# Layer norms of a four-stage tower: statistics by batch-norm instructions, one copy handed to ScalarE, and another order of GpSimd's steps

## The chip, the core and the metric

The kernel runs on one core of one Trainium2 chip. The metric is the device time of one execution in microseconds (us). The profile is one execution taken by the hardware profiler. Five engines work side by side, each through its own list of instructions in order: TensorE (PE, with its weight loads shown as PEld), VectorE (DVE), ScalarE (ACT), GpSimd (POOL) and SyncE (SP), which starts the DMAs. They meet only at semaphores: an instruction waits until a counter that other engines raise has reached a value.

## The reference, cut to what matters

32 sequences of 512 tokens, 64 features each. Four stages follow the embedding; each adds to the running `h` what it makes of the layer norm of `h`:

```python
def _layernorm(x, axis=-1, eps=1e-05):
    m = jnp.mean(x, axis=axis, keepdims=True)
    v = jnp.var(x, axis=axis, keepdims=True)
    return (x - m) / jnp.sqrt(v + eps)
...
h = _L0_tok_ref(x, token_W, pe)
h = h + _L0_attn_ref(_layernorm(h), Wq, Wk)             # softmax(q k / 8) x, per sequence
h = h + _L0_ffn_ref(_layernorm(h), route_id, ...)       # two routed 128x128 layers with relu
h = h + _L1_attn_ref(_layernorm(h), Wq, bq, ..., Wo, bo)
h = h + _L1_ffn_ref(_layernorm(h), Wg, bg, W1, b1, ...) # top 2 of 8 experts, gelu
```

## The kernel before

`H` holds all 32 sequences in SBUF, each as 128 partitions x 4 tiles x 64 features. After the embedding the kernel goes through the stages `a0` (attention), `f0` (routed FFN), `a1` (attention) and `f1` (mixture FFN). Each engine runs one loop over the 32 sequences per stage, written by hand, with a few first and last sequences unrolled (`sweep`: a loop over pairs; `sweep4`: over fours). Nothing reorders the instructions: the order is the order in which the code issues them. Each loop works on several sequences at once, `i` being the one in the middle of its stage.

A layer norm of one sequence goes from engine to engine. VectorE sums over the features (`norm_sum`, L636). GpSimd multiplies by -1/64 (L344) and adds the result to `H` (L350), which gives the centred `XC` (`norm_centre`). VectorE squares `XC` (L640), sums (L642) and adds eps (L644; `norm_squares`). GpSimd raises to the power -1/2 (L356) and then makes three tiles in `norm_scale`: `XN` = `XC` times the root (L363), the same once more into the high half of `XS`, rounded to fp32r (L368), and `XN` less that high half into the low half of `XS` (L371). TensorE turns `XS` (`turn`, L960), ScalarE copies the turned tile to `X2` (`evac_x`, L449). All of that runs ahead: in iteration `i` TensorE turns sequence `i+2`, GpSimd scales `i+3` and centres `i+4`, VectorE squares `i+4` and sums `i+5`. Past the last sequence of a stage the loops go on with the first ones of the next stage (`centre_on`, `scale_on`, `sum_on`, `squares_on`).

In an attention, TensorE works per sequence through: `spread_max` (L1026), which puts the four columns of negated row maxima `nmax` into a PSUM row by four matmuls with `nmax`, repeated to 128 columns, as the stationary operand; the projection of sequence `i+1` (L1002, L1003); `turn` of `i+2`; the scores (L1038, L1039) in four pieces, among them the scores for the maxima of `i+1` (L1013, four pieces) and `turn_back` of `i-1` (L985); last the values (L1047). VectorE makes the low part of the projection (L726), reduces the maxima of `i+1` (L732), finishes `i-1` (L739 to L743) between the second and third maximum, and does the statistics behind the fourth. ScalarE copies the output of `i-1` (L471), one row of the spread maxima (L492), the projection (L477), takes four exponentials (L499) and copies the next turned tile (L449).

In `f0`, TensorE does per sequence: `turn` of `i+2`, `enter0` of `i+1` (L1108, L1109), `leave0` of `i-2` (L1133), `turn_back` of `i-3` (L992), and the routed layers of `i-1` and `i` (L1124). VectorE adds the result of `i-3` to `H` (`add_back`, L794), sums (L636), makes `layer1` of `i-1` (L786), for which `leave0` in TensorE's next iteration waits, then the squares, then the expert weights of `i+1` (`experts_of`, L772).

During the embedding VectorE makes one-hot tiles (L629) that TensorE multiplies; from sequence `NORM` = 24 on, `first_norms` puts the statistics of the first sequences of `a0` between them, one sum and one square per two embedded sequences, and two more behind the 31st one-hot tile.

Of the kernel before, what the change touches and what calls it, by code (L numbers as in the profile page):

```python
# [26 lines left out]
P = 128  # L27
# [12 lines left out]
CENTRE, LOWER, FUSE, FUSED, NORM = 8, 15, 17, 20, 24  # L40
CONSTS = 8
# [31 lines left out]
class NormSignals:  # L73


    def __init__(self, sem, tag):
        self.xh_done = sem(f"{tag}_xh_done")
        self.sqsum_ready = sem(f"{tag}_sqsum_ready")
        self.sum_ready = sem(f"{tag}_sum_ready")
        self.xc_ready = sem(f"{tag}_xc_ready")  # L80
        self.sq_ready = sem(f"{tag}_sq_ready")
# [94 lines left out]
def tower_kernel(nc, tokens, route, pack, experts, out):  # L176
# [3 lines left out]
    with ExitStack() as ctx:  # L180
# [32 lines left out]
        ninv = sb("ninv", [P, NT])  # L213
# [16 lines left out]
        stat = sb("stat", [P, 2, 4, NT])  # L230
        var = sb("var", [P, NT])
        XC = sb("XC", [P, 2, NT, D])
        SQ = sb("SQ", [P, NT, D])
# [46 lines left out]
        mean_done, sigma_done, xn_done = sem("mean_done"), sem("sigma_done"), sem("xn_done")  # L280
# [46 lines left out]
        def _(pool):  # L327
# [3 lines left out]
            pl.memset(ninv[:, :], -1.0 / D).then_inc(consts_set, 1)  # L331
# [9 lines left out]
            def norm_centre(s, before, phase, i, par):  # L341

                pool.wait_ge(s.sum_ready, i + 1)
                pl.tensor_tensor(stat[:, par, 1, :], stat[:, par, 0, :], ninv[:, :], ALU.mult).then_inc(mean_done, 1)  # L344
                pool.wait_ge(mean_done, phase * NSEQ + i + 1)
                if not known(i) or i >= 2:
                    pool.wait_ge(s.var_ready, i - 1)
                elif before is not None:
                    pool.wait_ge(before.var_ready, NSEQ - 1 + i)
# [3 lines left out]
            def norm_scale(s, before, phase, i, par, lane):  # L353

                pool.wait_ge(s.var_ready, i + 1)
                pl.tensor_tensor(stat[:, par, 3, :], stat[:, par, 2, :], half[:, :], ALU.pow).then_inc(sigma_done, 1)  # L356
# [5 lines left out]
                scale = over(stat[:, par, 3, :], D - 1)  # L362
                pl.tensor_tensor(XN[:, lane, :, 1:D], XC[:, par, :, 1:D], scale, ALU.mult).then_inc(xn_done, 1)  # L363
                if not known(i) or i >= 2:
                    pool.wait_ge(s.xt_ready, i - 1)
                elif before is not None:
                    pool.wait_ge(before.xt_ready, NSEQ - 1 + i)
                pl.tensor_tensor(XS[:, par, :, 1:D], XC[:, par, :, 1:D], scale, ALU.mult).then_inc(s.xh_done, 1)  # L368
                pool.wait_ge(xn_done, phase * NSEQ + i + 1)
# [4 lines left out]
            def centre_on(s, before, after, phase, i, par):  # L374

                if has(i):
                    norm_centre(s, before, phase, i, par)
                elif after is not None:
                    norm_centre(after, s, phase + 1, i - NSEQ, par)

            def scale_on(s, before, after, phase, i, par, lane):
                if has(i):
                    norm_scale(s, before, phase, i, par, lane)
                elif after is not None:
                    norm_scale(after, s, phase + 1, i - NSEQ, par, lane)
# [21 lines left out]
        def _(act):  # L407
# [30 lines left out]
            for i in range(EARLY + HIGHS + 2, NSEQ - 2):  # L438
                embed(i)
# [907 lines left out]
```

## Time and profile before

| | us |
|---|---|
| median of 3 runs (lowest, highest) | 981.36 (980.45, 982.9) |
| the profiled execution | 982.62 |
| its span | 980.8 |
| TensorE busy | 917.0 (93%) |
| VectorE busy | 639.7 (65%) |
| ScalarE busy | 549.0 (56%) |
| GpSimd busy | 485.0 (49%) |
| GpSimd waiting at L344 for VectorE's sum L636 | 309.9 in 93 waits |

The chain that ended last lies 69% on TensorE, 12% on GpSimd, 10% on VectorE. Busy shares are means over five stretches that differ: the embedding until about 65 us, `a0` to about 297, `f0` to about 443, `a1` to about 669, `f1` to the end. So the profile is read stage by stage: in each, which engine's loop takes the whole of an iteration, and which wait stands at the head of TensorE's.

### The profile page before, as it was taken

Reading aid. Unit: us, or ns where it says so; the run is one execution under the profiler, and the core shown is the slowest. Engines: PE = TensorE matmul, PEld = TensorE weight load, DVE = VectorE, ACT = ScalarE, POOL = GpSimd, SP = SyncE. Lnnn points to the kernel's source line nnn. Section 1 sums busy time; section 2 is a strip of 40 time slices with the busy share of each in tenths; the row PEclk is TensorE's granted clock in tenths of the full one; section 3 lists DMA queues with packets and bytes.
Section 4 is the critical chain, followed back from the end, with each engine's and each line's share of the span. In section 5 each row is a group of like instructions: output and inputs, shape, how many; then the busy total and the mean of one; then the engine's idle time right before and its main releaser. Section 6 shows DMA issues by size and latency. Waiting matters only on the chain.

```text
span 980.8 us, 20932 instructions
## 1 busy us (share of the span) xinstructions
PE 917.0 (93%) x6198; PEld 647.7 (66%) x6198; DVE 639.7 (65%) x1842; ACT 549.0 (56%) x1067; POOL 485.0 (49%) x780
## 2 busy tenths in 40 slices
PE   4879999999998888888999999998999999999998
PEld 3657676767665555555666676766777777777775
DVE  5766877777777888886777878785434444344331
ACT  2325565665655555554656565655566566655664
POOL 0064455554558888992545454545443434434310
PEclk9979999999999999999999999999999999999999
DMA  4000000000001222210000000000000000000000
GB/s 98 2 2 1 2 0 0 0 0 0 1 2 46 64 54 60 58 44 1 1 1 0 0 0 0 1 1 2 12 17 11 16 16 11 16 11 16 17 12 22
DMA packets 18991, 15.10 MB, mean 15 GB/s; under 512 B 5762, under 2 KB 18946, under 8 KB 18946
## 3 DMA queue, kind: packets, MB, share of 16 engines
q1 hardware_dynamic: 18946, 14.52, 5.4%
q8 instruction: 26, 0.43, 0.2%
q14 instruction: 19, 0.16, 0.0%
HBM read 10.32 MB, written 4.19 MB: 15 GB/s over the span
## 4 chain that ended last, share of the span: by engine, by line
PE 69%; POOL 12%; DVE 10%; issue 7%; DMA 1%; POOLq 0%; ACT 0%; DVEq 0%; SPq 0%
PE bank L1215 12%; PE bank L1047 9%; PE bank L1195 7%; PE bank L1196 6%; PE bank L1013 5%; PE bank L960 5%; DVE nmax L732 4%; POOL stat L356 4%; PE bank L1038 4%; PE bank L1039 4%; PE bank L1026 3%; PE bank L985 2%; POOL XN L363 2%; POOL XS L368 2%; POOL XS L371 2%
## 5 line engine op out<-in xcount | busy, mean ns | idle before, releaser
L732 DVE TENSOR_REDUCE nmax<-bank 128x1 fp32r<-128x512 f32 x256 | 170.2, 686 | 47.5 <-PE bank L1013 47.2
L344 POOL TENSOR_TENSOR stat<-stat,ninv 128x4 f32<-128x4 f32 x128 | 30.5, 238 | 309.9 <-DVE stat L636 309.9
L356 POOL TENSOR_TENSOR stat<-stat,half 128x4 f32<-128x4 f32 x128 | 134.2, 1048 | 97.0 <-DVE stat L644 94.4
L499 ACT ACTIVATE PT<-bank 128x512 f32<-128x512 f32 x256 | 146.0, 596 | 60.7 <-PE bank L1039 55.5
L548 ACT ACTIVATE PT<-bank 128x512 f32<-128x512 f32 x256 | 132.5, 604 | 12.4 <-PE bank L1196 12.2
L1047 PE MATMUL bank<-PT,XN 128*64 128x256 f32 x1024 | 124.6, 385 | 0.0
L1215 PE MATMUL bank<-PT,W 128*64 128x256 f32 x1024 | 124.4, 385 | 0.0
L471 ACT ACTIVATE OT<-bank 128x256 f32<-128x256 f32 x96 | 36.8, 384 | 156.1 <-PE bank L1047 104.8
L449 ACT ACTIVATE X<-bank 128x512 fp32r<-128x512 f32 x128 | 76.2, 595 | 73.2 <-PE bank L960 73.2
L1013 PE MATMUL bank<-X,QH 128*128 128x512 f32 x256 | 108.3, 425 | 8.1 <-DVE nmax L732 1.4
L1038 PE MATMUL bank<-QH,X 128*128 128x512 f32 x256 | 112.8, 441 | 0.4 <-ACT Q L492 0.4
L1195 PE MATMUL bank<-X,WH 128*128 128x512 f32 x256 | 108.6, 424 | 0.8 <-ACT K L539 0.8
L1196 PE MATMUL bank<-K,WL 80*128 80x512 f32 x256 | 102.9, 402 | 0.0
L371 POOL TENSOR_TENSOR XS<-XN,XS 128x252 fp32r<-128x252 f32 x128 | 93.7, 732 | 18.3
L960 PE MATMUL bank<-W,XS 128*128 128x128 f32 x512 | 81.5, 282 | 22.4 <-POOL XS L371 22.4
L1039 PE MATMUL bank<-Q,X 128*128 128x512 f32 x256 | 101.1, 395 | 0.0
L1047 PEld LDWEIGHTS bank<-PT,XN 128*64 128x64 f32 x1024 | 67.8, 136 | 43.3 <-ACT PT L499 15.5
L960 PEld LDWEIGHTS bank<-W,XS 128*128 128x128 f32 x512 | 59.8, 142 | 55.3 <-POOL XS L371 24.1
L1215 PEld LDWEIGHTS bank<-PT,W 128*64 128x64 f32 x1024 | 68.1, 136 | 34.0 <-issue 5.0
L350 POOL TENSOR_TENSOR XC<-H,stat 128x256 f32<-128x256 f32 x128 | 79.0, 617 | 20.0 <-POOL stat L344 16.3
L363 POOL TENSOR_TENSOR XN<-XC,stat 128x252 f32<-128x252 f32 x128 | 77.6, 607 | 10.8 <-POOL stat L356 1.6
L794 DVE TENSOR_TENSOR H<-H,bank 128x256 f32 (+1 forms) x64 | 27.0, 421 | 84.6 <-PE bank L992 84.5
(138 smaller groups left out, 1646.6 us busy)
## 6 DMA issues: line engine op xcount, KB each, us to landing
WR<-experts SPq DMA_DIRECT2D x64, 129.0 KB, 2.0
out<-H SPq DMA_DIRECT2D x32, 128.0 KB, 1.7
W<-pack SPq DMA_DIRECT2D x5, 252.5 KB, 4.0
W<-pack SPq DMA_DIRECT2D x1, 251.5 KB, 4.7
W<-pack SPq DMA_DIRECT2D x1, 243.0 KB, 5.7
tk<-tokens SPq DMA_DIRECT2D x1, 64.0 KB, 4.5
route_sb<-route SPq DMA_DIRECT2D x1, 0.2 KB
```

What stands on the lines that cost most here:

```text
L356: pl.tensor_tensor(stat[:, par, 3, :], stat[:, par, 2, :], half[:, :], ALU.pow).then_inc(sigma_done, 1)
L499: sc_.activation(PT[:, par, kt, :], bank[4 + kt % 2][:, :], ACT.Exp, scale=SCALE).then_inc(s.e_ready, 1)
L548: sc_.activation(G[:, e, :], bank[UP[e % 4]][:, :], ACT.Gelu).then_inc(f1.gelu_ready, 1)
L732: v.tensor_reduce(nmax[:, par, t:t + 1], bank[2 + t % 2][:, :], axis=AX, op=ALU.max, negate=True).then_inc(s.max_ready, 1)
L960: last = nc.tensor.transpose(bank[0][:, t * P:(t + 1) * P], f32(XS[:, par, t, :]), w("ident"))
L1013: mm(bank[2 + t % 2][:, :], QH[:, par, t * P:(t + 1) * P], X2[:, par, :], start=True, stop=True).then_inc(s.s_ps, 1)
L1038: mm(o, X2[:, par, cols], QH[:, par, :], start=True, stop=False)
L1039: mm(o, X2[:, par, cols], Q2[:, par, :], start=False, stop=True).then_inc(s.st_ps, 1)
L1047: last = mm(bank[6][h * D:(h + 1) * D, 0:HALF], XN[:, lane, kt, :], PT[:, par, kt, h * HALF:(h + 1) * HALF], start=(kt == 0), stop=(kt == ...
L1195: mm(o, WH[:, a:a + HID], X2[:, par, :], start=True, stop=False)
L1196: mm(o, WL[0:D + 2 * NEXP1, a:a + HID], K2[0:D + 2 * NEXP1, par, :], start=False, stop=True)\
L1215: last = mm(bank[5 + par][h * D:(h + 1) * D, 0:HALF], w2[:, e, :], G[:, e, h * HALF:(h + 1) * HALF], start=False, stop=(e == NEXP1 - 1))
```

## The change

The statistics are taken from `H` itself, by VectorE alone: four `bn_stats` (one per tile of 64 features), and behind a wait four `bn_aggr`, which give mean and variance; a memset of eps and an add make variance + eps (`moments`, `moments_end`). The sum, GpSimd's mean, VectorE's square, its sum and the scaling by 1/64 go, and with them the trip from VectorE to GpSimd and back. In the attentions the block stands where squares and sum stood, behind the fourth maximum, but for sequence `i+5` at once. In `f0` it stands between `add_back` and `layer1`; before, only the sum stood there and the squares behind `layer1`. In `f1` the two halves stand where sum and squares stood.

GpSimd subtracts the mean (`centre`: the power, then `H` less the mean), multiplies once (`scale`) and makes the low part (`low`); the order in an iteration is `scale` of `i+3`, `centre` of `i+4`, `low` of `i+3`. The rounded high half of `XS` is now a ScalarE copy of `XN` (`round_high`): behind the second exponential in the attentions, behind `evac_x` in `f0`, between the two groups of four gelus in `f1`, and at three places around the end of the embedding. ScalarE's loops go over fours instead of pairs. `first_norms` starts at sequence 14 and takes one sequence in every three, five in all. In `spread_max`, `nmax` is no longer repeated to 128 columns: the stationary operand has one column, and one row of PSUM is written.

The diff, cut to its core:

```diff
-CENTRE, LOWER, FUSE, FUSED, NORM = 8, 15, 17, 20, 24
+CENTRE, LOWER, FUSE, FUSED, NORM = 8, 15, 17, 20, 14
...
-            def norm_centre(s, before, phase, i, par):
-                pool.wait_ge(s.sum_ready, i + 1)
-                pl.tensor_tensor(stat[:, par, 1, :], stat[:, par, 0, :], ninv[:, :], ALU.mult).then_inc(mean_done, 1)
...
-                pl.tensor_tensor(XC[:, par, :, :], hb(i), over(stat[:, par, 1, :], D), ALU.add)\
-                    .then_inc(s.xc_ready, 1)
...
-                pl.tensor_tensor(XS[:, par, :, 1:D], XC[:, par, :, 1:D], scale, ALU.mult).then_inc(s.xh_done, 1)
...
+            def centre(s, i, par):
                 pool.wait_ge(s.var_ready, i + 1)
+                pl.tensor_tensor(rstd[:, par, :], VE[:, par, :], half[:, :], ALU.pow).then_inc(sigma_done, 1)
+                pl.tensor_tensor(XC[:, par, :, 1:D], H[:, bass.ds(i, 1), :, 1:D].rearrange("p a t d -> p (a t) d"),
+                                 over(MV[:, par, :, 0], D - 1), ALU.subtract).then_inc(s.xc_ready, 1)
+            def scale(s, before, phase, i, par, lane):
                 pool.wait_ge(sigma_done, phase * NSEQ + i + 1)
+                pool.wait_ge(s.xc_ready, i + 1)
...
+                pl.tensor_tensor(XN[:, lane, :, 1:D], XC[:, par, :, 1:D], over(rstd[:, par, :], D - 1), ALU.mult)\
+                    .then_inc(xn_done, 1)
+            def low(s, i, par, lane):
                 pool.wait_ge(s.xh_done, i + 1)
                 pl.tensor_tensor(XS[:, par, :, D + 1:2 * D], XN[:, lane, :, 1:D], f32(XS[:, par, :, 1:D]),
                                  ALU.subtract).then_inc(s.xs_ready, 1)
...
+                    on(scale, s, before, after, phase, i + 3, 1 - par, ahead)
+                    on(lambda s_, b_, p_, i_: centre(s_, i_, par), s, before, after, phase, i + 4)
+                    on(lambda s_, b_, p_, i_: low(s_, i_, 1 - par, ahead), s, before, after, phase, i + 3)
...
+            def round_high(s, before, phase, i, par, lane):
+                act.wait_ge(xn_done, phase * NSEQ + i + 1)
+                if not known(i) or i >= 2:
+                    act.wait_ge(s.xt_ready, i - 1)
...
+                sc_.activation(XS[:, par, :, 1:D], XN[:, lane, :, 1:D], ACT.Copy).then_inc(s.xh_done, 1)
...
+            def moments(s, i, par):
+                for t in range(NT):
+                    ins = v.bn_stats(ST[:, par, t, :], H[:, bass.ds(i, 1), t, :].rearrange("p a d -> p (a d)"))
+                ins.then_inc(s.stats_ready, 1)
+            def moments_end(s, before, i, par):
+                dve.wait_ge(s.stats_ready, i + 1)
+                if not known(i) or i >= 2:
+                    dve.wait_ge(s.xc_ready, i - 1)
...
+                v.memset(VE[:, par, :], EPS)
+                for t in range(NT):
+                    ins = v.bn_aggr(MV[:, par, t, :], ST[:, par, t, :])
+                ins.then_inc(s.pair_ready, 1)
+                dve.wait_ge(s.pair_ready, i + 1)
+                v.tensor_tensor(VE[:, par, :], VE[:, par, :], MV[:, par, :, 1], ALU.add).then_inc(s.var_ready, 1)
...
-                sum_on(f0, a1, i + 5, 1 - par)
+                moments_on(f0, a1, i + 5, 1 - par)
+                moments_end_on(f0, a0, a1, i + 5, 1 - par)
                 if not known(i) or i >= 1:
                     layer1(i - 1, 1 - par)
-                squares_on(f0, a1, i + 4, par)
...
-                        last = mm(bank[7][:, t * P:(t + 1) * P], nmax[:, par, t:t + 1].to_broadcast([P, P]),
+                        last = mm(bank[7][0:1, t * P:(t + 1) * P], nmax[:, par, t:t + 1],
                                   IR[:, :], start=True, stop=True)
```

The order of the instructions moves at three places on which the text below rests. GpSimd, one iteration of `f0` (`stat<-stat,half` is the power; the operands name the tiles). Before:

```order
L344 TENSOR_TENSOR stat<-stat,ninv 128x4
L350 TENSOR_TENSOR XC<-H,stat 128x256
L356 TENSOR_TENSOR stat<-stat,half 128x4
L363 TENSOR_TENSOR XN<-XC,stat 128x4x63
L368 TENSOR_TENSOR XS<-XC,stat 128x4x63
L371 TENSOR_TENSOR XS<-XN,XS 128x4x63
```

GpSimd in `f0` now, from one multiplication to the next (`rstd` is the root, `MV` mean and variance):

```order
L354 TENSOR_TENSOR XN<-XC,rstd 128x4x63
L342 TENSOR_TENSOR rstd<-VE,half 128x4
L343 TENSOR_TENSOR XC<-H,MV 128x4x63
L360 TENSOR_TENSOR XS<-XN,XS 128x4x63
L354 TENSOR_TENSOR XN<-XC,rstd 128x4x63
```

Six instructions per sequence are now four, and the low part comes last, behind the power and the difference of the next sequence.

VectorE, one iteration of `f0`, before (`F<-bank,WC` is `layer1`, `WC<-WR,WS` is `experts_of`):

```order
L794 TENSOR_TENSOR H<-H,bank 128x256
L636 TENSOR_REDUCE stat<-H 128x4
L786 TENSOR_SCALAR F<-bank,WC 128x4x64 x2
L640 TENSOR_TENSOR SQ<-XC 128x256
L642 TENSOR_REDUCE var<-SQ 128x4
L644 TENSOR_SCALAR stat<-var 128x4
L772 TENSOR_TENSOR WC<-WR,WS 128x258 x2
```

VectorE in `f0` now:

```order
L805 TENSOR_TENSOR H<-H,bank 128x256
L647 BN_STATS ST<-H 128x6 x4
L656 MEMSET VE 128x4
L658 BN_AGGR MV<-ST 128x2 x4
L661 TENSOR_TENSOR VE<-VE,MV 128x4
L797 TENSOR_SCALAR F<-bank,WC 128x4x64 x2
L783 TENSOR_TENSOR WC<-WR,WS 128x258 x2
```

The whole of the statistics, ten instructions, now stands ahead of `layer1`, where one stood.

ScalarE, one iteration of an attention, before (`PT<-bank` are the exponentials, `Q<-bank` the row of maxima):

```order
L471 ACTIVATE OT<-bank 128x256
L492 ACTIVATE Q<-bank 1x512
L477 ACTIVATE QH<-bank 128x512
L499 ACTIVATE PT<-bank 128x512 x4
L449 ACTIVATE X<-bank 128x512
```

ScalarE in an attention now:

```order
L475 ACTIVATE OT<-bank 128x256
L497 ACTIVATE Q<-bank 1x512
L481 ACTIVATE QH<-bank 128x512
L504 ACTIVATE PT<-bank 128x512 x2
L402 ACTIVATE XS<-XN 128x4x63
L504 ACTIVATE PT<-bank 128x512 x2
L453 ACTIVATE X<-bank 128x512
```

The copy into `XS` stands between the second and the third exponential.

## Rows read from the trace of the kernel before

**Rows 1.** Windows view: stretch, length, busy us (count) by engine, granted clock, DMA share, GB/s.
```profile
65.25:80.20 14.95, 13.72 (x53) 9.07 (x50) 7.64 (x14) 5.64 (x10) 3.61 (x6) 0.61 0.00 1
...
300.00:385.00 85.00, 70.66 (x371) 46.63 (x370) 71.78 (x168) 45.83 (x96) 75.97 (x114) 1.00 0.23 59
...
680.00:970.00 290.00, 289.43 (x1973) 209.52 (x1973) 116.34 (x668) 174.78 (x341) 103.45 (x166) 1.00 0.04 14
```

**Rows 2.** Timeline, TensorE, attention: start us, length us, line, tiles, shape, count.
```profile
80.19 0.66 PE L1026 MATMUL bank<-IR,nmax 128*128 128x128 f32 x4
...
143.70 0.66 PE L1026 MATMUL bank<-IR,nmax 128*128 128x128 f32 x4
```

**Rows 3.** Timeline, TensorE, second FFN.
```profile
744.82 0.51 PE L1172 MATMUL bank<-GHL,X 128*128 128x16 f32 x4
...
749.37 0.40 PE L1179 MATMUL bank<-IB,MK 128*128 128x128 bf16 x4
```

**Rows 4.** Timeline, ScalarE, one attention sequence; in brackets the idle time ahead and its releaser.
```profile
136.71 0.38 ACT L471 ACTIVATE OT<-bank 128x256 f32<-128x256 f32 x1 [1.62 <-PE bank L1047]
137.31 0.59 ACT L492 ACTIVATE Q<-bank 1x512 fp32r<-1x512 f32 x1 [0.21 <-PE bank L1026]
...
140.32 1.28 ACT L499 ACTIVATE PT<-bank 128x512 f32<-128x512 f32 x2 [0.51 <-PE bank L1039]
```

**Rows 5.** Timeline, TensorE, one sequence of the first FFN.
```profile
346.52 0.66 PE L960 MATMUL bank<-W,XS 128*128 128x128 f32 x4 [0.67 <-POOL XS L371]
...
347.58 0.65 PE L1133 MATMUL bank<-F,W 128*64 128x256 f32 x4
348.16 0.44 PE L992 MATMUL bank<-W,OT 128*128 128x128 f32 x2
348.44 1.89 PE L1124 MATMUL bank<-F,WC 128*128 128x256 f32 x8
```

**Rows 6.** Timeline, GpSimd, the same sequence.
```profile
346.42 0.38 POOL L344 TENSOR_TENSOR stat<-stat,ninv 128x4 f32<-128x4 f32 x1
346.98 0.61 POOL L350 TENSOR_TENSOR XC<-H,stat 128x256 f32<-128x256 f32 x1 [0.18 <-POOL stat L344]
...
349.47 0.61 POOL L368 TENSOR_TENSOR XS<-XC,stat 128x252 fp32r<-128x252 f32 x1
350.22 0.72 POOL L371 TENSOR_TENSOR XS<-XN,XS 128x252 fp32r<-128x252 f32 x1
```

**Rows 7.** Timeline, VectorE, first FFN.
```profile
348.75 0.42 DVE L794 TENSOR_TENSOR H<-H,bank 128x256 f32 x1 [0.47 <-PE bank L992]
349.09 0.41 DVE L636 TENSOR_REDUCE stat<-H 128x4 f32 x1
349.50 0.88 DVE L786 TENSOR_SCALAR F<-bank,WC 128x256 f32<-128x256 f32 x2
350.30 0.92 DVE L640 TENSOR_TENSOR SQ<-XC 128x256 f32<-128x256 f32 x1
```

**Rows 8.** Timeline, VectorE, attention.
```profile
136.47 0.42 DVE L640 TENSOR_TENSOR SQ<-XC 128x256 f32<-128x256 f32 x1
...
138.45 0.69 DVE L726 TENSOR_TENSOR Q<-bank,QH 128x512 fp32r<-128x512 f32 x1 [0.52 <-ACT QH L477]
```

**Rows 9.** Timeline, TensorE, end of the embedding and the first sequences of both attentions.
```profile
63.98 0.34 PE L928 MATMUL bank<-T,OH 128*128 128x64 bf16 x3 [4.04 <-DVE OH L629]
...
70.89 1.12 PE L1026 MATMUL bank<-IR,nmax 128*128 128x128 f32 x4 [0.78 <-DVE nmax L732]
...
448.61 0.90 PE L1026 MATMUL bank<-IR,nmax 128*128 128x128 f32 x4 [0.79 <-DVE nmax L732]
...
456.92 0.66 PE L1026 MATMUL bank<-IR,nmax 128*128 128x128 f32 x4
```

**Rows 10.** Timeline, VectorE, second FFN: four small instructions.
```profile
746.18 0.36 DVE L833 MAX8 top<-g 128x8 f32<-128x8 f32 x4
```

**Rows 11.** Groups by line: count, busy us, mean ns of one, idle us before.
```profile
L644 DVE TENSOR_SCALAR stat<-var 128x4 f32<-128x4 f32 x128 | 27.2, 212 | 4.4
```

More of the change, by code:

```diff
@@ L372, in norm_scale, with on @@
                                  ALU.subtract).then_inc(s.xs_ready, 1)
[L374 removed]
+            def on(step, s, before, after, phase, i, *rest):
                 if has(i):
[L377 removed]
+                    step(s, before, phase, i, *rest)
                 elif after is not None:
[L379 to L385, printed above, removed]
+                    step(after, s, phase + 1, i - NSEQ, *rest)
             def norms(s, before, after, phase):
                 def body(i, par, lane):
[L389 to L390 removed]
+                    ahead = (lane + 3) % 4
+                    on(scale, s, before, after, phase, i + 3, 1 - par, ahead)
+                    on(lambda s_, b_, p_, i_: centre(s_, i_, par), s, before, after, phase, i + 4)
+                    on(lambda s_, b_, p_, i_: low(s_, i_, 1 - par, ahead), s, before, after, phase, i + 3)
                 sweep4(pool, body)
[L395 removed]
+            centre(a0, 0, 0)
             for i in range(3):
[L397 to L398 removed]
+                scale(a0, None, 0, i, i % 2, i)
+                centre(a0, i + 1, 1 - i % 2)
+                low(a0, i, i % 2, i)
             norms(a0, None, f0, 0)
@@ L408, in _, with high_on @@
             sc_ = nc.scalar
+            def round_high(s, before, phase, i, par, lane):
+                act.wait_ge(xn_done, phase * NSEQ + i + 1)
+                if not known(i) or i >= 2:
+                    act.wait_ge(s.xt_ready, i - 1)
+                elif before is not None:
+                    act.wait_ge(before.xt_ready, NSEQ - 1 + i)
+                sc_.activation(XS[:, par, :, 1:D], XN[:, lane, :, 1:D], ACT.Copy).then_inc(s.xh_done, 1)
+            def high_on(s, before, after, phase, i, par, lane):
+                if has(i):
+                    round_high(s, before, phase, i, par, lane)
+                elif after is not None:
+                    round_high(after, s, phase + 1, i - NSEQ, par, lane)
             def embed(i):
@@ L439, in _ @@
                 embed(i)
+                if i >= NORM + 5 and (i - NORM - 5) % 3 == 0 and i <= NORM + 8:
+                    j = (i - NORM - 5) // 3
+                    round_high(a0, None, 0, j, j % 2, j)
             def evac_x(s, i, par):
@@ L500, in body @@
                                        scale=SCALE).then_inc(s.e_ready, 1)
+                        if kt == 1:
+                            high_on(s, before, after, layer * 2, i + 3, 1 - par, (lane + 3) % 4)
                     evac_x_on(s, after, i + 2, par)
-                sweep(act, body)
+                sweep4(act, body)
                 meanwhile()
@@ L755, in body @@
                         maxima(i + 1, 1 - par, range(2, NT))
-                    squares_on(s, after, i + 4, par)
-                    sum_on(s, after, i + 5, 1 - par)
+                    moments_on(s, after, i + 5, 1 - par)
+                    moments_end_on(s, before, after, i + 5, 1 - par)
                 sweep(dve, body)
```

97 lines of the change are left out of this document (33 added, 64 removed).

## The prediction

> **What bounds the kernel now.** I read the windows by stage first, since the five stretches have different limits. In `f1` TensorE is busy 289.43 of 290 us [rows 1]: nothing that the change does on the other engines can shorten it, and it is left out of the sum. In `f0` TensorE is busy 70.66 of 85 us and GpSimd 75.97 with 114 instructions, six per sequence, so 19 sequences in 85 us, 4.47 us each [rows 1]. Then the timeline of one `f0` sequence. TensorE's iteration begins with the turn L960, which has waited 0.67 us for GpSimd's low part (L371) [rows 5]; GpSimd's own list runs from 346.42 to 350.22 + 0.72, 4.52 us with no wait but one of 0.18 for itself [rows 6]. So GpSimd's list bounds `f0`. What comes next is TensorE: from the turn at 346.52 to the modelled end of the routed layers, 348.44 + 1.89, are 3.81 us [rows 5].
>
> In the attentions, nine sequences lie between the spreads at 80.19 and 143.70: 7.06 us each [rows 2]. There no engine has its list full, but TensorE's order is a ring: spread, ScalarE's copy of the row (it idles 0.21 us until the spread ends [rows 4]), scores, maxima on VectorE, values, next spread. Whatever shortens the spread shortens the ring. GpSimd is no part of it.
>
> At the start of `a0`, TensorE idles 4.04 us for a one-hot tile, because VectorE is at the statistics of the first sequences, and then runs 65 to 80 us at a mean granted clock of 0.61, between the levels 2.4 and 1.2 GHz [rows 9, 1].
>
> **The change part by part.** *GpSimd in `f0`.* The mean goes, 346.42 to 346.98 with its own wait, 0.56 us; the second multiplication goes, 349.47 to 350.22, 0.75 us [rows 6]. That leaves 4.47 - 1.31 = 3.16 us of list per sequence, below TensorE's 3.81. It now waits for ScalarE's copy before the low part, but the power and the difference of the next sequence stand ahead of that and fill the time. The new round is turn, `evac_x`, copy, low part, turn: the turn 0.66 [rows 5], a ScalarE copy of 128x512 about 0.59 and one of 128x252 about 0.38 [rows 4], the low part 0.72 [rows 6], some 0.3 for four hand-overs (my estimate), 2.65 us in all, and it has 3.81.
>
> *VectorE in `f0`.* This is the part to watch, because the whole of the statistics, call it M, now stands ahead of `layer1`, and `leave0` in TensorE's next iteration waits for that. The round: `turn_back` starts 348.16, `add_back` 348.75: 0.59. `add_back` to the next instruction: 0.34. Then M. Then `layer1`, 349.50 to 350.30: 0.80. About 0.1 to TensorE (estimate), and from `leave0` to `turn_back` 347.58 to 348.16: 0.58 [rows 5, 7]. Together 2.41 + M per sequence.
>
> M is not in the trace. Four instructions on 8 elements take 0.36 us [rows 10]: 0.09 each. A sum of 256 elements takes 0.41 us [rows 7], an instruction on four 0.212 [rows 11]: 0.8 ns per element, so 64 elements add 0.05. So `bn_stats` 4 x 0.14, `bn_aggr` 4 x 0.09, memset 0.1, add 0.21: M = 1.23, say 1.25. Bounds: all eight at 0.09 and 0.2 for the rest, 0.9; all eight at 0.212 and 0.3 for the rest, 2.0. The round is then 3.66 us, bounds 3.31 and 4.41. At 1.25 TensorE's 3.81 is still the longer. I take 3.85, a gain of 0.62 in 4.47, over 30 sequences (the first ones fill the pipe): **18.6 us**. Bounds: 4.41 gives 2; 3.64, if TensorE's next turn starts under the modelled tail of 0.17, gives 25.
>
> Squares go from VectorE as well. In `f0` the square took 0.92 us beside GpSimd's work [rows 7], in the attention, with GpSimd idle, 0.42 [rows 8]. The Trainium skill, "SBUF — State Buffer", § Who interferes with whom, says that a VectorE instruction with two SBUF inputs and a GpSimd instruction that reads SBUF block each other whole, and reductions never; the two rows agree. By that rule the new statistics read free of GpSimd, all but the last add, which has two SBUF inputs; what it would do if it met GpSimd is the first rival.
>
> *The one-column spread.* Four matmuls with a full stationary operand and 128 moved columns take 0.66 us [rows 2]. Four with a full fp32r operand and only 16 columns still take 0.51; four bf16 ones with 128 columns, whose loads are lighter, take 0.40 [rows 3]. So the loads set the pace, and taking them away gives up to 0.66 - 0.40 = 0.26. I take 0.20 per sequence, because the full load of the projection's operand comes right behind and now shows. ScalarE follows at once: its idle 0.21 ahead of the row's copy is what lets it start earlier by that much [rows 4]. Lower bound 0. Over 62 sequences of the two attentions: **12.4 us**, bounds 0 and 16. The Trainium skill, "TensorE: Matmul & The Clock Gate", § LDWEIGHTS, makes the load proportional to the columns; the rows agree. By its § Back-to-back issue gap, 81 ns per matmul of 128 columns in a stream of pairs, the gain would be some 0.02 per sequence smaller, an estimate from that page.
>
> *ScalarE's copy.* It costs about 0.38 us, as L471 on 256 elements does, in the attentions ahead of the third exponential, where ScalarE idles 0.51 [rows 4]. Nothing, if `XN` is there: GpSimd multiplies `i+3` as soon as the values of `i-1` are done, that is at the spread, and the copy's place is three copies and two exponentials later. Queued behind that wait are the third and fourth exponential and so the values; were `XN` late by more than 0.1, each sequence would pay for it. In `f1` it stands in front of the second four gelus, where TensorE is several matmuls from needing them.
>
> *VectorE in the attentions.* The old block runs from 136.47 to about 137.93, 0.52 ahead of 138.45 [rows 8]: 1.46 us. M = 1.25 in its place costs nothing; up to 1.46 + 0.52 it is hidden by the wait for the projection's copy.
>
> *The start.* The same amount of statistics, 5 x 1.25 = 6.3 us, is spread over sequences 14 to 26 and no longer waits for GpSimd. The stall of 4.04 us [rows 9] goes, but blocks that now stand earlier delay one-hot tiles too; I take 1.7, bounds 0 and 4.04. The first sequence of `a0` takes 80.19 - 70.89 = 9.30 us, at the low clock behind that stall; that of `a1`, with no such stall, 456.92 - 448.61 = 8.31 [rows 9, 2]. I take 1.0 for this and 0.7 for the three or so microseconds ahead of it, bounds 0 and 3. Together **3.4 us**, bounds 0 and 7.
>
> *The sum* against the profiled execution of 982.62 us (span 980.80, 1.82 outside it): 18.6 + 12.4 + 3.4 = 34.4, so a span of 946.4 and an execution of 948.2. The median of the runs is 1.26 below the profiled one: 947.
>
> **The rivals.** *First: VectorE takes over `f0`.* M is nearer 2, through dearer instructions or because the add is held by a GpSimd instruction of 0.61 to 0.72 [rows 6]: 1.25 + 0.7 = 1.95. The round is 4.36, `f0` gains 3.3, the start about 1: with 12.4 that makes 16.7, **965**. For it: three rounds of wait inside M. Against: GpSimd stands waiting for that very add when it comes, if the phases are as I think.
>
> *Second: the spread gains nothing*, because the moved columns or the fp32r type set its pace after all, or the ring waits elsewhere (the maximum ahead of the spread). 12.4 goes: **959**. Against it is the row of 16 columns.
>
> *Third, slower: the new statistics cost far more.* The place is the same. `f0` breaks even at M = 2.06; in the attentions VectorE has 0.52 us before the projection's low part is late, and a little more in its waits for scores. At M = 2.7: `f0` 30 x 0.64 = +19; in the attentions 0.72 beyond the hidden 1.98 per sequence, of which I leave half, 62 x 0.36 = +22, in place of -12; start +4. That is some 45 more: **1026**. It decides from M about 2.4, where what `f0` loses outweighs what spread and start still give. For that each of the eight would have to cost 0.27, three times the small instructions that I see and more than the 0.212 of the dearest row.
>
> **How the numbers follow.** Forecast 947: 0.65. First rival 0.17, second 0.11, third 0.04; the last 0.03 is for both of the first two at once, about 976. The range runs from 936 (the upper bounds of `f0` and half of those of the other two) to 967, beyond the first rival. A measurement tells about 0.3% (3 us) from no change; all cases but the third lie farther on the fast side, so faster 0.94, and of the third's 0.04 with some room for what I don't see: same 0.02, slower 0.04.
>
> **What would show it.** Right: in `f0` the turn's wait for GpSimd is gone or short, the distance between turns is 3.8 to 3.9, and `bn_stats` and `bn_aggr` show means of about 0.1 to 0.2 us; the four spread matmuls take 0.45 or less and spreads lie 6.85 apart; ScalarE shows no wait at the copy in the attentions; the 4.04 stall is gone. Wrong: TensorE waits in `f0` at `leave0` for VectorE (first rival); spreads still 7.05 apart (second); ScalarE waiting at the copy for GpSimd, or TensorE less than full in `f1`, would break what I cost at nothing.

## The result and the profile after

The changed kernel takes 935.67 us (median of 4, 934.51 to 936.95) against 980.9 us (978.98 to 982.9) of the kernel before on the same chip: a ratio of 0.9539, 95% interval [0.9513, 0.9565]. The profiled execution took 936.95 us with a span of 935.1; before it was 982.62 and 980.8. So the direction was right and the size was not: 45.7 us of span between the two profiled executions where 34.4 had been forecast (45.2 between the medians), and a time 0.3 us below the lower end of the range.

The windows view gives the stages again, with the columns of [rows 1]: the stretch, its length, busy time (count) of PE, PEld, DVE, ACT and POOL, granted clock, DMA share, GB/s.

```profile
65.00:80.00 15.00, 13.11 (x68) 8.98 (x67) 8.58 (x22) 7.98 (x17) 4.80 (x7) 0.89 0.01 2
80.00:284.00 204.00, 200.54 (x1264) 139.59 (x1263) 158.05 (x542) 135.96 (x273) 88.36 (x121) 1.00 0.00 1
300.00:385.00 85.00, 83.52 (x458) 59.02 (x457) 76.52 (x343) 56.73 (x138) 74.88 (x92) 1.00 0.27 70
640.00:930.00 290.00, 290.00 (x1992) 209.71 (x1988) 109.10 (x801) 181.84 (x368) 79.01 (x109) 1.00 0.04 14
```

In `f0` GpSimd's 114 instructions in 85 us have become 92, four per sequence, so 23 sequences where there were 19, and TensorE is now busy 83.52 of 85. In `f1` it is full, as before. In `a0` it is busy 200.54 of 204. The clock behind the embedding is 0.89 where it was 0.61.

I laid the 45.7 out by milestones of TensorE, the first and last spreads of each attention and the turns of `f0` (us, from the span's start):

| stretch | before | after | gain | forecast |
|---|---|---|---|---|
| to the first spread, and `a0`'s first sequence | 70.89 + 9.30 | 69.26 + 7.88 | 3.05 | 3.4 |
| `a0` and `a1`, 30 distances between spreads each | 211.52 + 211.23 | 202.78 + 203.25 | 16.7 | 12.4 |
| `f0`, 31 distances between turns | 136.91 | 112.54 | 24.4 | 18.6 |
| into and out of `f0`, `a1`'s first sequence | 28.3 | 29.6 | -1.3 | 0 |
| from `a1`'s last spread to the end | 312.65 | 309.81 | 2.8 | 0 |

The spread, on TensorE's timeline in an attention (start, length, line, tiles, shape, count); these rows answer [rows 2].

```profile
138.02 0.40 PE L1037 MATMUL bank<-IR,nmax 128*1 128x128 f32 x4
138.26 0.44 PE L1013 MATMUL bank<-X,AH 128*128 128x512 f32 x1
```

The four matmuls take 0.40 us instead of 0.66, and the projection (L1013) starts 0.24 behind the spread, before 0.50; spreads lie 6.76 us apart in `a0` and 6.78 in `a1`, on the mean.

In `f0`, one sequence on TensorE, in answer to [rows 5], and VectorE's from one `add_back` (L805) to the next, in answer to [rows 7].

```profile
332.94 0.60 PE L971 MATMUL bank<-W,XS 128*128 128x128 f32 x4
...
333.61 0.40 PE L1120 MATMUL bank<-X,WL 128*128 128x512 f32 x1
334.06 0.65 PE L1144 MATMUL bank<-F,W 128*64 128x256 f32 x4
...
334.93 1.89 PE L1135 MATMUL bank<-F,WC 128*128 128x256 f32 x8
336.65 0.60 PE L971 MATMUL bank<-W,XS 128*128 128x128 f32 x4
```

```profile
331.57 0.41 DVE L805 TENSOR_TENSOR H<-H,bank 128x256 f32 x1
331.90 0.59 DVE L647 BATCH_NORM_STATS2 ST<-H 128x6 f32 x4
332.64 0.06 DVE L656 MEMSET VE<- 128x4 f32 x1 [0.15 <-DVE ST L647]
332.64 0.38 DVE L658 BATCH_NORM_AGGREGATE MV<-ST 128x2 f32<-128x6 f32 x4
333.06 0.17 DVE L661 TENSOR_TENSOR VE<-VE,MV 128x4 f32<-128x4 f32 x1
333.14 0.87 DVE L797 TENSOR_SCALAR F<-bank,WC 128x256 f32<-128x256 f32 x2
334.25 1.18 DVE L783 TENSOR_TENSOR WC<-WR,WS 128x258 f32<-128x258 f32 x2 [0.24 <-DVE F L797]
335.36 0.41 DVE L805 TENSOR_TENSOR H<-H,bank 128x256 f32 x1
```

The turn (L971) no longer waits for GpSimd. Turns are 3.71 and 3.74 us apart in alternation. The next turn starts 1.72 behind the routed layers (334.93 to 336.65), under the last 0.17 of their modelled 1.89. VectorE goes from one `add_back` to the next in 3.79 and 3.66 us in alternation, and it waits only for its own results, 0.15 in every other sequence and 0.24. (The waits view puts half of the 0.24s down to ScalarE's L530, whose end falls within 0.03 us of `layer1`'s. By the code that wait asks for the L530 of the sequence before, long done.) TensorE waits for VectorE: its `leave0` (L1144) starts 0.45 and 0.48 behind L1120, and in 300 to 390 us the waits view has

```profile
PEld bank L1144 <- DVE F L797: 6.6, 14, 0.5
```

(us in total, times, longest), the loads of `leave0` behind VectorE's `layer1`. The other 11 loads idle there 5.5 us without a named wait, and even where the wait for `layer1` is gone (`e4_end_behind`, below) 25 loads idle 9.1; so the starts count more here than this row. The statistics block M is 331.90 to 333.14, 1.24 us here and 1.12 in the next sequence, as sized.

Two theories were open after this. For the attentions: the 0.28 us per sequence are the spread's own load, or partly come from the statistics. For `f0`: TensorE is the bound at 3.72, as the prediction had it at 3.85, or VectorE is.

### The profile page after: what moved, and what is told of

Same layout as the page of the kernel before. It is cut to its first block, busy times and chain, and to the rows that moved or that the text cites. A ratio compares the mean times of both kernels' runs of the same rounds, so it can differ in the third digit from the quotient of the medians.

```text
span 935.1 us, 21847 instructions
## 1 busy us (share of the span) xinstructions
PE 891.6 (95%) x6198; PEld 631.5 (68%) x6198; DVE 603.8 (65%) x2610; ACT 576.6 (62%) x1195; POOL 384.1 (41%) x523
## 4 chain that ended last, share of the span: by engine, by line
PE 83%; DVE 12%; issue 2%; ACT 1%; DMA 1%; DVEq 0%; POOL 0%; SPq 0%; ACTq 0%
PE bank L1226 13%; PE bank L1058 13%; PE bank L1206 7%; PE bank L1024 7%; PE bank L1207 6%; PE bank L971 5%; DVE nmax L743 5%; PE bank L1049 5%; PE bank L1050 5%; PE bank L1135 4%; PE bank L996 3%; PE bank L1037 2%; PE bank L1013 2%; PE bank L1014 2%; PE bank L1003 2%
## 5 line engine op out<-in xcount | busy, mean ns | idle before, releaser
L360 POOL TENSOR_TENSOR XS<-XN,XS 128x252 fp32r<-128x252 f32 x128 | 98.0, 765 | 211.6 <-ACT XS L402 211.6
L342 POOL TENSOR_TENSOR rstd<-VE,half 128x4 f32<-128x4 f32 x128 | 129.2, 1009 | 119.6 <-DVE VE L661 119.6
L354 POOL TENSOR_TENSOR XN<-XC,rstd 128x252 f32<-128x252 f32 x128 | 78.3, 612 | 183.9 <-PE bank L1058 183.7
L343 POOL TENSOR_TENSOR XC<-H,MV 128x252 f32<-128x252 f32 x128 | 85.1, 665 | 0.0
L836 DVE TENSOR_REDUCE g<-bank 128x32 f32<-128x64 f32 x32 | 7.2, 224 | 118.0 <-PE bank L1183 118.0
L971 PE MATMUL bank<-W,XS 128*128 128x128 f32 x512 | 79.3, 277 | 0.8 <-POOL XS L360 0.8
L647 DVE BATCH_NORM_STATS2 ST<-H 128x6 f32 (+1 forms) x512 | 77.4, 210 | 3.8 <-DVE top L849 1.7
L1024 PEld LDWEIGHTS bank<-X,QH 128*128 128x128 f32 x256 | 48.5, 190 | 45.0 <-DVE nmax L743 36.0
```

The costliest lines, as they stand in the source:

```text
L342: pl.tensor_tensor(rstd[:, par, :], VE[:, par, :], half[:, :], ALU.pow).then_inc(sigma_done, 1)
L971: last = nc.tensor.transpose(bank[0][:, t * P:(t + 1) * P], f32(XS[:, par, t, :]), w("ident"))
L1024: mm(bank[2 + t % 2][:, :], QH[:, par, t * P:(t + 1) * P], X2[:, par, :], start=True, stop=True).then_inc(s.s_ps, 1)
```

## Experiments

**The spread alone, and everything but the spread.** To the kernel before (`e1_spread_only`) the one edit is added, from the changed kernel (`e2_full_spread`) it is taken away:

```diff
-    last = mm(bank[7][:, t * P:(t + 1) * P], nmax[:, par, t:t + 1].to_broadcast([P, P]),
+    last = mm(bank[7][0:1, t * P:(t + 1) * P], nmax[:, par, t:t + 1],
```

> The kernel before with the one-column spread alone. Theory (the spread is worth its own 0.27 us per sequence, whatever the statistics do): the interval from spread to projection falls from 0.50 to 0.235, spreads lie 6.78 to 6.80 apart, 62 x 0.27 = 16.7 us, about 964. The turns of f0 stay 4.47 apart and the stall of 4.04 in the embedding stays. Rival (part of the attentions' gain comes from the new statistics, because VectorE and GpSimd meet less): spreads 6.85 or more apart, the time 968 or more. The entry of f1 (last spread of a1 to the second turn's iteration, 18.16 before, 16.17 after): if the lower clock there hangs on the statistics it stays near 18, if on the spread it falls to about 16.2.

> The changed kernel with the row maxima repeated to 128 columns again. Theory (independent parts): the spread alone is lost, spreads 7.02 to 7.04 apart, 936 + 16.7 = 952.4; f0 keeps its turns 3.72 apart and the start its gain. Rival (statistics give part of the attentions' gain): spreads 6.9 to 6.95 apart, 945 to 948. At the entry of f1 the same question as in the run with the spread alone, from the other side.

Alone, it gave a quarter of what I expected: 978.24 us, ratio 0.9958 [0.9942, 0.9975], spreads 6.99 apart. Without it the changed kernel takes 953.86 us, ratio 0.9712 [0.9695, 0.9728], spreads 7.02 and 7.04 apart. Apart the two give 0.42% and 2.88%, together 4.61%; the missing 1.31%, some 13 us of 980.9, comes only with both. The second run came out as the theory had it, 7.02 to 7.04, but the first did not, and so the theory of independent parts fell. Its rival was on the right side but too mild. The statistics alone bring the attentions hardly anything either.

The profile of the run with the spread alone says where it went. TensorE itself, in the windows of 90 to 270 us (columns of [rows 1]), before and with the spread alone:

```profile
90.00:270.00 180.00, 176.99 (x1073) 124.73 (x1073) 141.26 (x307) 108.76 (x204) 94.36 (x154) 1.00 0.00 0
```

```profile
90.00:270.00 180.00, 172.19 (x1082) 118.57 (x1080) 148.28 (x310) 109.39 (x206) 93.79 (x153) 1.00 0.00 0
```

Before, TensorE was busy 176.99 of 180 us: its own list filled the attention. With a shorter spread it is busy 172.19 and waits. What it waits for begins with VectorE's add to `H`. By groups (count, busy us, mean ns, idle us ahead), from 90 to 270 us, before, with the spread alone, and in the changed kernel:

```profile
L743 DVE TENSOR_TENSOR H<-H,ON 128x256 f32 (+1 forms) x26 | 11.7, 449 | 3.3
```

```profile
L743 DVE TENSOR_TENSOR H<-H,ON 128x256 f32 (+1 forms) x26 | 17.7, 682 | 3.3
```

```profile
L754 DVE TENSOR_TENSOR H<-H,ON 128x256 f32 (+1 forms) x26 | 11.1, 425 | 3.3
```

Then, with the spread alone, the timeline of GpSimd and of VectorE at that add, and the wait of the spread (80 to 290 us):

```profile
140.20 0.73 POOL L371 TENSOR_TENSOR XS<-XN,XS 128x252 fp32r<-128x252 f32 x1
```

```profile
140.44 0.77 DVE L743 TENSOR_TENSOR H<-H,ON 128x256 f32 x1
141.13 1.27 DVE L732 TENSOR_REDUCE nmax<-bank 128x1 fp32r<-128x512 f32 x2
```

```profile
PE bank L1026 <- DVE nmax L732: 4.5, 19, 0.3
```

GpSimd's low part runs from 140.20 to 140.93, and the add, issued at 140.44, takes 0.77 instead of 0.43. The third and fourth maximum stand behind the add on VectorE, and the spread waits for the fourth, 19 times. In the kernel before, the add came 0.27 us later behind the spread (5.34 us against 5.07, medians of 90 to 270 us), and the low part at the same distance (4.76 in both), so that the add met only its last piece. The Trainium skill, "SBUF — State Buffer", § Who interferes with whom, has it that a VectorE instruction with two SBUF inputs and a GpSimd instruction that reads SBUF block each other; these rows agree, with 0.23 us on the mean of the add against before.

So the attention has two rounds, and the longer counts: TensorE's own list with the full spread, 7.02 to 7.05, and one through the held add and the last maximum, 6.99. To test it I moved GpSimd's work, with and without the one-column spread.

**GpSimd's order in the old kernel.** Old statistics, old second multiplication; two calls change places in GpSimd's loop, with the one-column spread (`e7_order_and_spread`) and without (`e7_order_only`).

```diff
-    centre_on(s, before, after, phase, i + 4, par)
     scale_on(s, before, after, phase, i + 3, 1 - par, (lane + 3) % 4)
+    centre_on(s, before, after, phase, i + 4, par)
```

> The kernel before, old statistics and all, with the one-column spread and with the order of two calls in GpSimd's loop changed: scale_on of i+3 ahead of centre_on of i+4, so that GpSimd's low part lies behind the spread and no longer beside VectorE's add to H. Theory (in the run with the spread alone the add to H took 0.68 us instead of 0.45 because it met GpSimd's low part, and the last maximum and the spread waited for it): the add falls to 0.42 to 0.45, spreads lie 6.76 to 6.80 apart, the two attentions lose 62 x 0.27 = 17 us against before; f0 is read apart, since the order changes there too; with f0 as before some 965. Rival (it is the new statistics' shorter block on VectorE, or the missing trip to GpSimd, that made the spread pay): spreads stay near 6.99, some 978.

> The kernel before with the changed order on GpSimd alone, the spread still over 128 columns. Theory (two rounds, the longer one counts; the round over the full spread is 7.02 to 7.05): the add to H at 0.42 to 0.45, spreads 7.02 to 7.05 apart, attentions as before; the difference to the run with the spread is 62 x 0.26 = 16 us. Rival (the order alone gives the gain, the spread nothing): spreads at 6.8.

The distance between spreads, mean of `a0` in us (before 7.05):

| | spread over 128 columns | over one |
|---|---|---|
| old order on GpSimd | 7.05 | 6.99 |
| old statistics, changed order | 7.02 | 6.78 |
| changed kernel | 7.02 | 6.76 |

With the old statistics and the other order the spread gives its full 0.25. With both edits the low part ends 0.9 us ahead of the add:

```profile
151.82 0.73 POOL L371 TENSOR_TENSOR XS<-XN,XS 128x252 fp32r<-128x252 f32 x1
...
153.46 0.43 DVE L743 TENSOR_TENSOR H<-H,ON 128x256 f32 x1
```

So what the attentions needed from the change beside the spread was GpSimd out of the way of one add, not cheaper statistics. The times, 999.15 us, ratio 1.0162 [1.012, 1.0203], and 1015.1, 1.0349 [1.0323, 1.0376], are above `before`, not below it (my 965 took `f0` as before): in `f0` the order costs more than it gives in the attentions, turns 5.54 apart. There VectorE's square waits for the difference that now stands last on GpSimd, and GpSimd's power for the square (waits view, 290 to 440 us):

```profile
DVE SQ L640 <- POOL XC L350: 57.9, 27, 2.4
...
POOL stat L356 <- DVE stat L644: 33.5, 28, 1.2
```

With statistics from `H` alone that loop through VectorE does not exist, and that is why the changed kernel can have this order in both stages.

**How many columns.** The changed kernel with `nmax` repeated to 64 columns (`e2_half_spread`; `bank[7][0:64, ...]`, `to_broadcast([P, 64])`).

> The changed kernel with the row maxima repeated to 64 columns. Theory (the load of the stationary operand costs in proportion to its columns, and four such loads set the pace): the interval from spread to projection is half way between 0.235 (1 column) and 0.50 (128), about 0.37, spreads 6.89 apart, about 944. Rival (the load is hidden up to some width): near 0.235 and 936, or near 0.50 and 952.

One run, 940.98 us, spreads 6.81 and 6.83 apart. The timelines with 64 and with 128 columns (the latter of `e2_full_spread`):

```profile
132.01 0.45 PE L1037 MATMUL bank<-IR,nmax 128*64 128x128 f32 x4
132.30 0.45 PE L1013 MATMUL bank<-X,AH 128*128 128x512 f32 x1
```

```profile
133.12 0.66 PE L1037 MATMUL bank<-IR,nmax 128*128 128x128 f32 x4
133.62 0.44 PE L1013 MATMUL bank<-X,AH 128*128 128x512 f32 x1
```

From spread to projection: 0.24 us with one column, 0.29 with 64, 0.50 with 128. Neither of my two. The load's own record grows evenly: median 82, 135 and 189 ns. The Trainium skill, "TensorE: Matmul & The Clock Gate", § LDWEIGHTS, gives a load in ns as its columns divided by 1.2; 64 columns more would cost some 53 ns, an estimate from that page. The trace agrees in the growth, 53 and 54 ns, but has a constant part of some 80 besides. Four loads grow by 0.21 us per 64 columns. Of the first 64, 0.05 shows in the interval, of the second 64 all of it: so some of a load seems to lie behind the matmuls of 128 moved columns, up to a width between the two; at which width is not shown.

**VectorE's list in `f0`, longer.** The changed kernel with the four `bn_stats` of `f0` done twice, the extra four into a tile that nothing reads (`e3_stats_twice`).

```diff
+    for t in range(NT):
+        v.bn_stats(ST2[:, par, t, :], H[:, bass.ds(i, 1), t, :].rearrange("p a d -> p (a d)"))
     for t in range(NT):
         ins = v.bn_stats(ST[:, par, t, :], ...)
```

> The changed kernel with the four bn_stats of f0 done twice, the extra four into a tile that nobody reads: VectorE's list and its round over layer1 grow by 0.5 to 0.6 us per sequence in f0 alone. Theory (VectorE holds f0 at 3.72 with no slack worth the name): turns 4.2 to 4.3 apart, 30 x 0.55 = 16 us more, 952. Rival (TensorE is the bound and VectorE has some slack s): the turns grow by 0.55 - s; at s = 0.2 they are 4.07 apart and the time 946.

951.66 us, ratio 0.9695 [0.9664, 0.9725]; turns 4.21 and 4.24 apart, 0.50 more than 3.72. The whole addition arrives at TensorE (four `bn_stats` more take VectorE 0.51): VectorE has no slack in `f0`.

**And shorter for TensorE.** The second half of `f0`'s statistics behind `layer1` (`e4_end_behind`).

```diff
     moments_on(f0, a1, i + 5, 1 - par)
-    moments_end_on(f0, a0, a1, i + 5, 1 - par)
     if not known(i) or i >= 1:
         layer1(i - 1, 1 - par)
+    moments_end_on(f0, a0, a1, i + 5, 1 - par)
```

> The changed kernel with the second half of f0's statistics (bn_aggr, memset, add) moved behind layer1; the first half stays ahead of it. Theory (VectorE holds f0 now, through the round over layer1 and through its own two waits for results): leave0's wait for layer1 goes, turns 3.64 to 3.67 apart instead of 3.72, and the last leave0s of the stage start 0.5 sooner: 2 to 3 us, 932.5 to 933.5. Rival 1 (TensorE itself is the bound at 3.72): no change, 935 to 936.5. Rival 2 (GpSimd gets variance + eps 0.5 us later and its low part becomes late for the turn): turns 3.8 or more, 938 or more.

932.52 us, ratio 0.9489 [0.9474, 0.9505]. Turns are 3.58 to 3.59 apart, below even what the theory gave. The windows row of 300 to 385 us, and TensorE and VectorE from it:

```profile
300.00:385.00 85.00, 85.00 (x476) 60.63 (x475) 69.58 (x356) 59.21 (x144) 73.16 (x95) 1.00 0.29 73
```

```profile
331.84 0.60 PE L971 MATMUL bank<-W,XS 128*128 128x128 f32 x4
...
332.51 0.40 PE L1120 MATMUL bank<-X,WL 128*128 128x512 f32 x1
332.84 0.65 PE L1144 MATMUL bank<-F,W 128*64 128x256 f32 x4
...
335.43 0.60 PE L971 MATMUL bank<-W,XS 128*128 128x128 f32 x4
```

```profile
332.70 0.77 DVE L783 TENSOR_TENSOR WC<-WR,WS 128x258 f32<-128x258 f32 x2
334.01 0.42 DVE L805 TENSOR_TENSOR H<-H,bank 128x256 f32 x1 [0.54 <-PE bank L1003]
```

`leave0` starts 0.33 behind L1120, where it was 0.45 and 0.48. TensorE is busy all of the 85 us, so 3.59 is its own list, and VectorE now waits 0.54 for it. VectorE's list shrank because its two waits for itself are covered, and because the expert weights (L783) take 0.77 where they took 1.18 beside GpSimd's difference and low part. Rival 2 has nothing in the trace: the turn shows no wait.

**The copy back on GpSimd.** The changed kernel with the high half of `XS` as a second multiplication on GpSimd, and no copy on ScalarE (`e5_gpsimd_high`).

```diff
     pl.tensor_tensor(XN[:, lane, :, 1:D], XC[:, par, :, 1:D], over(rstd[:, par, :], D - 1), ALU.mult)...
+    pl.tensor_tensor(XS[:, par, :, 1:D], XC[:, par, :, 1:D], over(rstd[:, par, :], D - 1), ALU.mult)...
```

> The changed kernel with the rounded high half made by GpSimd again (a second multiplication on GpSimd, no copy on ScalarE); everything else as changed. Theory (GpSimd's list bounds f0 again: 3.34 us of the changed kernel plus 0.75 to 0.9): turns 4.1 to 4.25 apart, f0 12 to 16 us longer, attentions and f1 as in the changed kernel: 948 to 952. Rival (what freed f0 was the mean and the round trip to VectorE, and the second multiplication fits in): turns 3.8 or less, under 939.

942.91 us, ratio 0.96 [0.9584, 0.9617], between the two. GpSimd's list in `f0` shows no wait (first fence), and VectorE's add of variance and eps lies beside its new multiplication L360 (second); below that, a row of the waits view of 300 to 390 us:

```profile
343.82 0.87 POOL L343 TENSOR_TENSOR XC<-H,MV 128x252 f32<-128x252 f32 x1
344.65 0.90 POOL L367 TENSOR_TENSOR XS<-XN,XS 128x252 fp32r<-128x252 f32 x1
345.51 0.60 POOL L354 TENSOR_TENSOR XN<-XC,rstd 128x252 f32<-128x252 f32 x1
346.08 0.60 POOL L360 TENSOR_TENSOR XS<-XC,rstd 128x252 fp32r<-128x252 f32 x1
346.78 1.01 POOL L342 TENSOR_TENSOR rstd<-VE,half 128x4 f32<-128x4 f32 x1
347.75 0.87 POOL L343 TENSOR_TENSOR XC<-H,MV 128x252 f32<-128x252 f32 x1
```

```profile
346.27 0.42 DVE L664 TENSOR_TENSOR VE<-VE,MV 128x4 f32<-128x4 f32 x1
```

```profile
PE bank L1147 <- DVE F L800: 6.0, 21, 0.4
```

GpSimd's list takes 3.93 us per sequence, turns lie 3.86 and 4.01 apart, and the extra instruction costs 0.6 to 0.7 from start to start, not 0.75 to 0.9. But TensorE doesn't wait at the turn for GpSimd, as it did before the change (0.2 us in all); it waits at `leave0` (L1147) for VectorE's `layer1`. VectorE's list is full as well: its add L664 takes 0.37 on the mean where it took 0.16 in the changed kernel, ends when GpSimd's multiplication ends (346.69 and 346.68), and the power follows it at 346.78. So the extra instruction costs both lists, and which of the two sets the pace is not separated here; that GpSimd alone is the bound again, as the theory has it, is not shown. The attentions are unchanged at 6.76. Of the 0.75 us by which `f0`'s turns came together, the statistics, with the order that they allow, gave some 0.53 (4.47 to 3.94) and the copy on ScalarE 0.22, some 7 us in all.

**The start.** The changed kernel with the first statistics from sequence 19 on (`e6_norm19`; `NORM` 14 to 19).

> The changed kernel with the first statistics from sequence 19 on instead of 14. Theory (the start gains because the statistics no longer wait for GpSimd, not by their place): the first spread within 0.5 us of 69.26, the time 935 to 937. Rival (the place matters: the blocks now lie nearer the end of the embedding and TensorE waits for the late ones): the first spread at 70.3 or later, 937 to 938.

933.65 us, ratio 0.9494 [0.9467, 0.9521]; the first spread at 66.24, 3.0 us earlier. Place matters, and the other way than my rival had it. The changed kernel's longest stall among the one-hot products, with what VectorE does ahead of it:

```profile
50.35 0.34 PE L939 MATMUL bank<-T,OH 128*128 128x64 bf16 x3 [3.21 <-DVE OH L638]
```

```profile
46.88 1.22 DVE L687 TENSOR_TENSOR WS<-WS,W 128x128 f32<-128x128 f32 x2
...
48.42 0.59 DVE L647 BATCH_NORM_STATS2 ST<-H 128x6 f32<-128x64 f32 x4
...
49.54 1.41 DVE L638 TENSOR_SCALAR OH<-bank,W 128x512 bf16<-128x512 f32 x2
```

The third block falls on sequence 20, right behind the products of the weights (L681 to L690, from 45.69), so TensorE waits for a one-hot tile behind both. And the products themselves take longer: L687 lies beside GpSimd's steps for an earlier block (46.62 to 47.95) and takes 1.22 us. From 19 on no block falls there, L687 takes 0.49 with GpSimd idle, and that stall is 0.82 us:

```profile
48.66 0.26 PE L939 MATMUL bank<-T,OH 128*128 128x64 bf16 x3 [0.82 <-DVE OH L638]
```

**Both edits together** (`e8_best`: `e4_end_behind` with `NORM` 19).

> The changed kernel with two edits that helped alone: the second half of f0's statistics behind layer1, and the first statistics from sequence 19 on, clear of the products at sequence 20. Theory (the two lie in different stages and add up): turns of f0 3.585 apart, first spread near 66.2, 935.7 - 3.1 - 2.0 = 930.6. Rival (the gain at the start is given back later by a colder clock or a wait): 932 to 933.

928.86 us (median of 5, 927.29 to 933.7), ratio 0.946 [0.9436, 0.9485]: the median is below those of both kernels, though the intervals overlap. In the milestones the two gains stand side by side, turns 3.58 to 3.59 apart and the first spread at 66.13: they add up. The profiled execution is the slowest of the five, 933.7 us; in it some 4 us are given back behind `a1` at a lower clock, as the rival had it (below).

## Where the prediction was right and where not

The step that failed is the sum, in two of its terms and in one that it put at nothing: `f0` at 3.85 us per sequence because TensorE's list was read as 3.81, where 3.59 is its list and VectorE's 3.72 the bound; the spread at 0.20, where 0.26 fell away; and the second FFN at 0, where 2.8 us went. `f0` and the attentions came out near or beyond the upper ends that the prediction gave them (25 and 16). In the attentions the mechanism was wrong in part as well. The range's lower end doesn't quite follow from its words either: `f0` at its upper bound and the other two half way to theirs give 937, and with half of those two bounds 945.

**What bounds the kernel.** Right for `f0` before: GpSimd's list. Wrong on the attentions: "There no engine has its list full" doesn't fit the windows, where TensorE is busy 176.99 of 180 us, and neither does "Whatever shortens the spread shortens the ring. GpSimd is no part of it." GpSimd was part of a second round, 0.06 us behind the first, and the spread alone ran into it. That the changed kernel moved GpSimd's low part out of the way was luck: the prediction gave the new order no part in the attentions.

**`f0`, 18.6 us forecast, 24.4 measured.** M was right (1.25 for 1.12 to 1.24), in part by luck: a wait of 0.15 was not in it, and the last add holds `layer1` back by 0.08 where 0.21 was taken. Two things in the step were off. TensorE's own list was put at 3.81, with the modelled tail of its last matmuls counted in; without a wait it is 3.59. The prediction knew the 0.17 of that tail, left it in, and the true figure was lower than even its bound of 3.64. And VectorE was summed only as a round through `leave0`, 2.41 + M = 3.66, never as a list: add, M, `layer1`, its own waits and the expert weights make 3.72, and that became the bound. The first rival, VectorE takes over `f0`, came true in kind, but at 3.72 us per sequence, not at its 4.36.

**The spread, 12.4 forecast, 16.7 measured in the attentions.** The load's price was under-sized: from spread to projection 0.26 fell away, the upper bound, where 0.20 was taken; the full load of the projection's operand behind it cost nothing of that. And it was booked as the spread's own, while 0.06 is all that it gives without the change on GpSimd. The second rival, "the ring waits elsewhere (the maximum ahead of the spread)", came true for the old kernel as soon as its spread was shortened. The rows that the prediction calls in agreement with a load proportional to its columns hold no load of another width; the runs above have one. Nor were the 81 ns per matmul met that the prediction cites: four with one column start the projection 0.24 us behind them, 60 ns each.

**The start, 3.4 forecast, 3.05 measured.** The stall of 4.04 went and a new one of 3.21 came, from a block that stands right behind other work of VectorE. The clock behind it is higher, and `a0`'s first sequence 1.42 shorter where 1.0 was taken; to the first spread 1.63 were gained where 2.4 were taken. That the sum is near is luck.

**Costs put at nothing.** ScalarE's copy waits for nothing in sum (128 copies, mean 414 ns, no idle time ahead); the wait that I feared stands on GpSimd, which can bear it (L360 behind L402, 211.6 us in all). VectorE's block in the attentions is hidden, as said. The stage borders were forgotten: the last turns of `f0` run without `enter0`, and there `leave0` waits 0.44 and 0.66 for a `layer1` that stands behind M. From the last turn to `a1`'s first spread are 12.63 us before and 13.94 after, and 12.66 in `e4_end_behind`, where those two waits are gone: that is where the -1.3 comes from.

**The second FFN, 0 forecast, 2.8 measured.** Of it 2.0 lies in the 18 us behind `a1`'s last spread; the other 0.8 I did not trace. The granted clock there, 9 to 13 us behind that spread, in the kernel before, the changed one and `e8_best`:

```profile
677.15:681.15 4.00, 3.81 (x12) 3.06 (x12) 0.00 (x0) 3.34 (x6) 1.08 (x2) 0.57 0.00 0
```

```profile
634.29:638.29 4.00, 4.00 (x20) 3.35 (x20) 1.59 (x13) 3.99 (x8) 0.61 (x1) 1.00 0.00 0
```

```profile
627.12:631.12 4.00, 4.00 (x12) 3.23 (x13) 0.00 (x0) 3.16 (x5) 0.00 (x0) 0.50 0.00 0
```

The kernel before falls to the lower level (1.2 GHz) here after a stretch with gaps, while VectorE chooses the experts; the changed kernel does not, after gaps as large (TensorE busy 2.30 and 2.26 of the 4 us ahead). But the spread alone and the changed kernel without it both stay at 1.00 too, and `e8_best` falls although `e4_end_behind` and `e6_norm19`, with the same instructions at this place, do not; `e5_gpsimd_high` and the two runs with the changed order fall too (0.58, 0.50, 0.72). In the profiled execution of `e8_best` the way from the last spread to the end is 313.8 us, against 309.8 in `e4_end_behind`. And the five executions of `e8_best` go from 927.29 us at a mean granted clock of 0.996 to 933.7, the profiled one, at 0.985, with the same instructions. So the 2.0 may belong to the executions that were profiled and not to the change; this is no effect of any one part that I could show, and its cause stays open.

The terms close the gap: `f0` 5.8, attentions 4.3, second FFN 2.8, less 0.3 at the start and 1.3 at the borders, make 11.3, which is 45.7 - 34.4. Of the 5.8, 3.9 are 30 times the 0.13 between 3.85 and 3.72; the rest is a 31st distance (0.75) and, for the most part, the first five of the stage, which shrank by 0.7 more than five times 0.75.

## What to carry to other kernels

Where two rounds are nearly equal, the price of an edit isn't its own: look for the wait that is next, and for an engine off the path whose work slides into it when the period shrinks. For an engine that is to take on work, sum its whole list with its waits for its own results, not only the round in which someone waits for it. A block of work put between others is best kept off the places where the same engine already has a long one.

## What the runs showed of the hardware

- Four `bn_stats` of 64 elements take 0.59 us on the timeline, 0.50 when four more are put in (`e3_stats_twice`), though each record is 210 ns long; four `bn_aggr` 0.38. They took 0.59 with GpSimd idle (48.42 in the embedding) and beside its low part (331.90) alike.
- The same add of 128x256 took 0.43 us clear of GpSimd and 0.68 on the mean beside its low part; the add of 4 elements behind `bn_aggr` has a mean of 163 ns in `a0` of the changed kernel, and 395 in that of `e5_gpsimd_high`, where GpSimd has one instruction more.
- A stationary operand of 64 columns costs hardly more than one of one column behind matmuls of 128 moved columns (0.29 and 0.24 us for four), one of 128 columns twice as much (0.50).
- The end of a matmul group as the records have it can lie 0.17 us behind the start of the next group; a TensorE bound is read from starts.
